# A graph layer's row fetches taken off ScalarE, and a bias folded into a matmul group

## The edit

ScalarE fetches no rows: the tiles it fetched are gathered by GpSimd like the others. The second layer's bias is no longer added by VectorE: a matmul with two contraction rows (ones against the two fp32r parts of the bias, repeated for 8 tiles) opens the accumulation in the bank, the four second-layer matmuls add to it, and the SiLU waits for TensorE. VectorE splits the bias once at the start.

```diff
     def tiles_of(g):
-        return TT if g == FULL else T - picked(g) - fetched(g)
+        return TT if g == FULL else T - picked(g)
...
             def second_silu(k, v):
-                act.wait_ge(s_biased, done(k, v))
+                act.wait_ge(s_z2, done(k, v))
...
-                for part, ahead in enumerate(FETCH):
-                    if fetched(g + ahead):
-                        fetch_rows(g + ahead, part)
...
-            def add_bias(k, v):
-
-
-                dve.wait_ge(s_z2, done(k, v))
-                z2 = z_ps[v % 2][:, :].rearrange("p (k f) -> p k f", f=H)
-                nc.vector.tensor_add(z2, z2, b2_rep[:, :].unsqueeze(1).to_broadcast([P, T, H])).then_inc(s_biased, 1)
+            def split_bias():
+
+                dve.wait_ge(s_w, 16 * n_weights)
+                nc.vector.tensor_copy(ones_r[:, :], ones[0:PARTS, :])
+                nc.vector.tensor_copy(b2_hi[:, :], b2_rep[0:PARTS, :]).then_inc(s_bias, 1)
+                dve.wait_ge(s_bias, 1)
+                nc.vector.tensor_sub(b2_parts[:, :], b2_rep[0:PARTS, :], b2_hi[:, :]).then_inc(s_bias, 1)
+                dve.wait_ge(s_bias, 2)
+                nc.vector.tensor_copy(b2_parts[0:1, :], b2_hi[0:1, :]).then_inc(s_bias, 1)
...
+                if v:
+                    dve.wait_ge(s_pair, done(k, v - 1))
...
-                add_bias(0, g + 1)
                 pair_messages(0, g + 1, tail=g + 1 == FULL)
...
-            def by_edges(to):
+            def by_edges(to, start=True):
 
                 for c in range(HT):
                     last = nc.tensor.matmul(to[:, c * P:(c + 1) * P], h_T[:, c * P:(c + 1) * P], w2_bd[:, :],
-                                            start=True, stop=True)
+                                            start=start, stop=start or c == HT - 1)
                 return last
 
             def second_layer(k, v):
                 pe.wait_ge(s_h, done(k, v))
-                by_edges(z_ps[v % 2]).then_inc(s_z2, 1)
+                if v == 0:
+                    pe.wait_ge(s_bias, 3)
+                nc.tensor.matmul(z_ps[v % 2][:, :], ones_r[:, :], b2_parts[:, :].unsqueeze(1).to_broadcast([PARTS, T, H]),
+                                 start=True, stop=False)
+                by_edges(z_ps[v % 2], start=False).then_inc(s_z2, 1)
```

More of the change, by code:

```diff
@@ L203, in gnn_layer @@
         b2_rep = sb("b2_rep", [P, H])
+        b2_hi = sb("b2_hi", [PARTS, H], F32R)
+        b2_parts = sb("b2_parts", [PARTS, H], F32R)
+        ones_r = sb("ones_r", [PARTS, P], F32R)
         base_bc = sb("base_bc", [P, Q * P])
-        row_i = sb("row_i", [1, 2, P], I32)
         base_i = sb("base_i", [1, Q * P], I32)
@@ L278, in gnn_layer @@
         s_ea = [sem(f"ea_loaded{q}") for q in range(RING)]
-        s_row_i = [sem(f"row_indices_loaded{j}") for j in range(2)]
-        s_fetched = [[sem(f"rows_fetched{j}_{o}") for o in range(2)] for j in range(2)]
         s_tail = sem("tail_src_loaded")
@@ L293, in gnn_layer @@
         s_z2 = sem("z2_done")
-        s_biased = sem("z2_biased")
+        s_bias = sem("bias_parts_made")
         s_msg = sem("messages_done")
@@ L381, in ring @@
             return v // CH % RING, v % CH
-        def fetch_of(g):
-            n = g // S - 2
-            return n % 2, n // 2
         def loaded(k, v):
@@ L451, in store_lot @@
                 sp.dma_start(out[bass.ds(b * LN, LN), :].rearrange("(k p) f -> p k f", p=P), y[:, 0:LT, :]).then_inc(lots.out, 16)
[L453 to L457, removed]
             def body(k, with_lot=True, last=False):
@@ L463, in body @@
                     load_window(k * B + (u + NW), u % NW)
-                    if k * B + u in ROWS_OF:
-                        load_row_indices(ROWS_OF[k * B + u])
                     if with_lot and u == LOT_LOAD:
@@ L666, in deviation @@
                 nc.scalar.activation(tables[:, :], zero_col[:, :], ACT.Silu, bias=zero_col[:, :])
[L668 to L678, removed]
             def step(g):
@@ L705, in redo @@
                     deviation(lots, b + first, LT)
-            row_regs = [act.alloc_register(f"row{i}") for i in range(ROWS)]
             with act.If(general == 0):
@@ L1016, in _ @@
                     prepare(0, g)
-                add_bias(0, 0)
+                split_bias()
                 pair_messages(0, 0)
@@ L1119, in transpose_inputs @@
                     pe.wait_ge(s_row, PICK_OF[k * B + v] + 1)
[L1120 to L1123, removed]
                 transpose_tiles(v % S).then_inc(s_in_T, 1)
```

## What the kernel has to compute

```python
m_in = concat([x[src], x[dst], edge_attr], axis=-1)        # 400000 x 144
h = silu(m_in @ W1 + b1)                                   # 400000 x 64
messages = silu(h @ W2 + b2)                               # 400000 x 64
agg = segment_sum(messages, dst, num_segments=12500)
upd = silu(concat([x, agg], axis=-1) @ W3 + b3)
out = layernorm(x + upd)
```

## The kernel as it stood

| | before |
|---|---|
| time, median of 3 runs | 3472.84 us (3472.69 to 3473.61) |
| time of the profiled execution | 3474.23 us |
| its span | 3472.4 us |
| TensorE matmul busy | 3326.3 us (96%) |
| VectorE busy | 2746.6 us (79%) |
| GpSimd busy | 2605.2 us (75%) |
| ScalarE busy | 1067.8 us (31%) |
| mean granted TensorE clock | 0.993 |
| chain that ended last, by engine | TensorE 40%, GpSimd 40%, issue 14%, DMA 5% |

### Profiler output for the unedited kernel

The page is one execution under the profiler, slowest core; times in us unless marked ns, Lnnn a source line. Parts: engine busy times, 40 slices in busy tenths (PEclk is TensorE's granted clock), DMA queues, the critical chain, the costliest instruction groups (busy, mean ns, idle before and its releaser), DMA issues.

```text
span 3472.4 us, 67803 instructions
## 1 busy us (share of the span) xinstructions
PE 3326.3 (96%) x19180; PEld 2577.1 (74%) x19180; DVE 2746.6 (79%) x4834; ACT 1067.8 (31%) x1714; POOL 2605.2 (75%) x2754
## 2 busy tenths in 40 slices
PE   4999999999999999999999999999999999999996
PEld 3777777777777777777777777777777777777775
DVE  5788888888888787878878788787877878778786
ACT  3332333332333332332322333232333322323223
POOL 7777777777777777777777777777777777777775
PEclk9999999999999999999999999999999999999998
DMA  7112121221212122122121222112121221221111
GB/s 179 36 37 47 36 43 36 45 41 36 50 36 43 36 43 43 36 43 43 39 40 36 45 41 43 36 36 50 36 43 36 43 43 36 43 43 38 39 29 31
DMA packets 335196, 150.32 MB, mean 43 GB/s; under 512 B 224958, under 2 KB 290527, under 8 KB 334822
## 3 DMA queue, kind: packets, MB, share of 16 engines
q0 software_dynamic: 87808, 90.09, 13.6%
q1 hardware_dynamic: 237238, 54.50, 7.4%
q10 hardware_dynamic: 9776, 1.37, 0.3%
HBM read 136.10 MB, written 9.62 MB: 42 GB/s over the span
## 4 chain that ended last, share of the span: by engine, by line
PE 40%; POOL 40%; issue 14%; DMA 5%; DVE 1%; ACT 0%; POOLq 0%; DVEq 0%; SPq 0%; ACTq 0%
POOL edge_in L551 40%; PE pick_ps L1176 24%; PE in_ps L1108 6%; PE z_ps L1137 4%; PE z_ps L1131 4%; DMA edge_in<-in_x_dram,src_i 3%; PE agg_ps L1159 1%; DMA node_terms<-h_T 1%; DMA sums<-in_x_dram 1%; PE agg_ps L1149 0%; DVE h_T L817 0%; PE agg_ps L1192 0%; ACT parts L610 0%; PE pick_ps L1192 0%; DVE z_ps L875 0%
## 5 line engine op out<-in xcount | busy, mean ns | idle before, releaser
L551 POOL DMA_INDIRECT edge_in<-in_x_dram,src_i x2744 | 2604.0, 949 | 838.9 <-issue 820.8
L1176 PE MATMUL pick_ps<-parts,rows_T 128*128 128x512 f32 (+1 forms) x9100 | 2124.4, 389 | 0.0
L1176 PEld LDWEIGHTS pick_ps<-parts,rows_T 128*128 128x128 f32 x9100 | 1629.7, 188 | 347.2
L650 ACT ACTIVATE z_ps<-z_ps,zero_col 128x512 f32<-128x512 f32 x391 | 258.8, 662 | 2062.4 <-DVE z_ps L859 2062.4
L1108 PEld LDWEIGHTS in_ps<-ident,edge_in 128*128 128x128 f32 x3128 | 338.5, 142 | 396.7 <-issue 385.4
L1108 PE MATMUL in_ps<-ident,edge_in 128*128 128x128 f32 x3128 | 428.2, 280 | 71.8 <-DMA edge_in<-in_x_dram,src_i 63.0
L870 DVE TENSOR_REDUCE every<-z_ps 128x64 f32<-128x512 f32 x391 | 270.6, 692 | 284.3 <-ACT z_ps L650 283.6
L859 DVE TENSOR_TENSOR z_ps<-z_ps,b_rep 128x512 f32<-128x512 f32 x391 | 272.5, 697 | 217.4 <-PE z_ps L1137 217.2
L642 ACT COPY in_T<-in_ps 128x1024 f32<-128x1024 f32 x391 | 397.2, 1016 | 139.9 <-PE in_ps L1108 131.6
L1137 PEld LDWEIGHTS z_ps<-w_bd,h_T 128*128 128x128 f32 x3128 | 408.8, 192 | 33.0 <-ACT h_T L646 1.7
L1137 PE MATMUL z_ps<-w_bd,h_T 128*128 128x128 f32 x3128 | 416.2, 276 | 0.8 <-ACT h_T L646 0.8
(11 more groups left out here) (104 smaller groups left out, 1122.7 us busy)
## 6 DMA issues: line engine op xcount, KB each, us to landing
edge_in<-in_x_dram ACTq DMA_DIRECT2D x3968, 0.2 KB
edge_in<-in_x_dram,src_i POOLq DMA_INDIRECT x2744
ea<-in_edge_attr_dram SPq DMA_DIRECT2D x48, 512.0 KB
w_in<-node_terms SPq DMA_DIRECT2D x391, 12.0 KB
node_terms<-h_T SPq DMA_DIRECT2D x12, 256.0 KB
node_terms<-lot_T SPq DMA_DIRECT2D x12, 256.0 KB, 2.5
y<-in_x_dram SPq DMA_DIRECT2D x15, 192.0 KB
term<-node_terms SPq DMA_DIRECT2D x15, 192.0 KB
```

What stands on the lines that cost most here:

```text
L551: pool.indirect_dma_start(out=edge_in[:, to_slot, t, XS], out_offset=None, in_=x[:, :], in_offset=bass.IndirectOffsetOnAxis(ap=indices[:, ...
L1176: last = nc.tensor.matmul(pick_ps[at % PICK_BANKS][:, 0:(b - a) * H], rows_T[:, n % ROW_SETS, c, :], parts[:, j, a:b, :].rearrange("p k f ...
```

## A guess before measuring

GpSimd was taken to bound the kernel: 31 more gathers at 1.255 us add 38.9 us to 3472.8, giving 3511.7 us, with nothing from VectorE's dropped additions or the bias matmul. Predicted 3512 us, between 3504 and 3536.

## Measured

Run time went up by 4.2%.

| | before | after |
|---|---|---|
| time, median of 8 runs each | 3473.85 us | 3619.31 us (3617.44 to 3621.92) |
| ratio, 95% interval | | 1.0419 [1.0408, 1.0431] |
| span of the profiled execution | 3472.4 us | 3620.3 us |
| TensorE matmul busy | 3326.3 us (96%) | 3556.9 us (98%) |
| VectorE busy | 2746.6 us (79%) | 2499.9 us (69%) |

The kernel became 4.2% slower, 145 us; 38 us were forecast. First the page's chain that ended last, of the changed kernel, by engine.

The account below looks back on a forecast made before the run.

Parts of the forecast that it names:

- That GpSimd sets the pace before, and that 31 more gathers add 38.9 us: GpSimd's row gathers, occupied end to end: 31 more tiles at 1.255 us each add 38.9 us.
- That VectorE's 391 additions earn nothing: Second layer's bias: taking 391 additions of 697 ns off VectorE saves no time, since nothing at the end waits for VectorE.
- That a bias matmul costs 0.23 us, its weight load hidden, so that TensorE at 8.74 us stays under GpSimd at 8.89: TensorE, each group: bias matmul priced like a pick matmul, 0.23 us, so 8.74 us against GpSimd's 8.89 us.
- The slow case that was named, a load that does not hide, 0.42 us and some 3540 us: TensorE: the bias matmul's weight load stays unhidden, costing some 0.42 us, a group 8.93 us, the time near 3540 us.
- That gathers speed up by 20 ns when VectorE does less, the way to a faster kernel that was named: GpSimd's gathers: 20 ns less each once VectorE drops 272 us of work, about 3457 us; chance of faster 0.04.

## Looking back

### Why the prediction was wrong

The main cause of the loss: the bias matmul took 0.62 us of TensorE in each of 391 groups, where about 0.23 us had been counted, and that lifted TensorE's own pace from 8.47 to 9.09 us a group, above GpSimd's 8.87 (7.083 gathered tiles a group, at 1.252 us each in the kernel with ScalarE's tiles moved to GpSimd and nothing else changed). 0.39 of the 0.62 us come from its shape: two contraction rows between matmuls of 128. With the same matmul padded to 128 rows the group took 8.70 us, and the kernel 3499.99 us in place of some 3620.

- **That GpSimd sets the pace before, and that 31 more gathers add 38.9 us: right.** With these tiles moved and nothing else changed the kernel took 3505.03 us against 3466.61, 38.4 us more.
- **That VectorE's 391 additions earn nothing: nearly right.** With the tiles moved, the kernel without these additions, its bias matmul padded to 128 rows, took 3499.99 us, and the one with them and no bias matmul 3505.03 us: about 5 us, of which the gathers' busy time makes 3.5 (2622.5 against 2626.0 us).
- **That a bias matmul costs 0.23 us, its weight load hidden, so that TensorE at 8.74 us stays under GpSimd at 8.89: this step failed.** The price was read from pick matmuls, which follow one another in tiles of 128 rows (a tile being the contraction rows and columns of TensorE's array that a matmul's weights fill). Same type and same width were taken for the same price, and the shape of the tile was not looked at. Padded to that shape the matmul did cost 0.23 us. With two rows, its own load and the load of the second layer behind it each started with their matmul and not ahead of it. A second 2-row matmul behind the first cost 0.21 us, so it is the change of shape that costs, not the shape or the matmul.
- **The slow case that was named, a load that does not hide, 0.42 us and some 3540 us: right in kind, too small.** It counted one load in the open. There were two, one at each border, and 0.62 us. The forecast's range ended at 3536 us, so that it left out even this case. At 0.62 us TensorE set the end all the way. With the bias matmul alone, and no tile moved, the kernel already took 3621.41 us.
- **That gathers speed up by 20 ns when VectorE does less, the way to a faster kernel that was named: not seen.** With the tiles moved the mean gather took 946 ns with the additions kept and 945 ns with them gone.

The Trainium skill, page TensorEngine Tiling (Array Packing), section Key Properties, says that a change of tiling mode drains TensorE. The trace agrees in so far as the loads at both borders do not run ahead and going into a 2-row tile and back costs 0.39 us together, 8.70 against 9.09 us a group; the drain itself no row shows, so that the mechanism behind the shape stays open.

A hint was to be had before the change. The timeline of the kernel before, in a stretch where TensorE set the pace, weight loads, at the step from 128-wide to 64-wide tiles and back:

```profile
623.41 0.19 PEld L1149 LDWEIGHTS agg_ps<-ident_r,find_key 128*128 128x128 f32 x1
623.67 0.20 PEld L1159 LDWEIGHTS agg_ps<-edge_in,pair 128*64 128x64 f32 x4
...
624.80 0.86 PEld L1108 LDWEIGHTS in_ps<-ident,edge_in 128*128 128x128 f32 x8 [0.81 <-issue]
```

and the matmuls:

```profile
623.44 0.30 PE L1149 MATMUL agg_ps<-ident_r,find_key 128*128 128x128 f32 x1
623.68 0.32 PE L1159 MATMUL agg_ps<-edge_in,pair 128*64 128x48 f32 x4
...
624.28 0.59 PE L1132 MATMUL z_ps<-in_T,w_in 128*64 128x512 f32 x1
624.80 1.09 PE L1108 MATMUL in_ps<-ident,edge_in 128*128 128x128 f32 x8
```

The way back is the clearer border: the first transpose's load waits 0.81 us and starts with its matmul, though the matmuls before it are 512 columns wide, and behind such a matmul a load of the same shape starts 0.23 us early. The first 64-wide load starts within 0.01 us of its matmul too, but that says less: behind a matmul of 128 columns a load leads by only 0.03 us even where the shape stays (L1149). What these borders cost, and whether the shape is the reason there, no run shows.

### What to carry to other kernels

When a matmul is put between others, compare the tile in the profile's rows, not only type and width: if its rows differ from its neighbours', the weight loads at both borders may come into the open, as they did here for 2 rows between 128. Where contraction rows are few, padding them with zeros to the neighbours' 128 may be the cheaper form, 0.23 against 0.62 us here. And before work is handed to the two engines that share the pace, work out both engines' own pace from a stretch in which each was the limit; here TensorE, at 8.47 us, had some 0.4 us a group to give under GpSimd's new 8.87 us, and the change asked for 0.62.

### What the runs showed of the hardware that was not expected

A 2-row matmul between 128-row matmuls costs 0.39 us more than the same matmul on 128 rows, though its weight load is no longer (median 181 against 187 ns) and it moves the same 512 columns. The extra is paid once for the change of shape and back: a second 2-row matmul adds 0.21 us, and its load runs ahead again. Whether shapes between, of 32 or 64 rows, cost the same was not run.
